# A decoder layer on one core: two programs joined into one, the first cross-attention scores issued between the last tiles of the projections, and each layer norm moved directly behind its output projection

## What was changed

Both programs become one block; the barrier, the second start of the engines and the second loading of `ident`, `masks` and the table set are gone. The semaphores of the self-attention that have reached their last count are used on from that count (`Tally`). The functions of `back` become generators: while the middle runs its last tiles, PE and DVE advance the lead by one use at a time as `AHEAD` says: three uses within `wo` of the last batch, three behind each of the four tiles of `q` of batches 2 and 3, 27 of the 31; the rest follow the middle. For this the middle uses only five PSUM banks from the last `wo` on, and the three score banks are left to the cross-attention. SP issues the gathers of groups 0 to 2, the values of batch 0 and the maxima of group 0 between its stores. In `MID`, `x1` of a batch stands right behind its `wo`, `v` of the last batch stands earlier, and `turn` of the last batch stands ahead of `qvar` of batch 2. Buffers move; `minima` has one buffer in place of two, with a wait for it; the last value tile is a tensor with a load of its own.

```diff
-    MID = (("c", 0), ("k", 0), ("c", 1), ("a", 0), ("v", 0), ("wo", 0), ("kvar", 0), ("x1", 0), ("k", 1), ("a", 1),
-           ("turn", 0), ("kvar", 1), ("c", 2), ("q", 0), ("wo", 1), ("v", 1), ("qvar", 0), ("x1", 1), ("c", 3),
-           ("k", 2), ("a", 2), ("turn", 1), ("kvar", 2), ("wo", 2), ("q", 1), ("v", 2), ("qvar", 1), ("x1", 2),
-           ("k", 3), ("a", 3), ("turn", 2), ("kvar", 3), ("wo", 3), ("q", 2), ("v", 3), ("qvar", 2), ("x1", 3),
-           ("turn", 3), ("q", 3), ("qvar", 3))
+    MID = (("c", 0), ("k", 0), ("c", 1), ("a", 0), ("v", 0), ("wo", 0), ("x1", 0), ("kvar", 0), ("k", 1), ("a", 1),
+           ("turn", 0), ("kvar", 1), ("c", 2), ("q", 0), ("wo", 1), ("x1", 1), ("v", 1), ("qvar", 0), ("c", 3),
+           ("k", 2), ("a", 2), ("turn", 1), ("kvar", 2), ("wo", 2), ("x1", 2), ("q", 1), ("v", 2), ("qvar", 1),
+           ("k", 3), ("v", 3), ("a", 3), ("turn", 2), ("kvar", 3), ("wo", 3), ("x1", 3), ("q", 2), ("turn", 3),
+           ("qvar", 2), ("q", 3), ("qvar", 3))
...
+    FIVE = mid_at["wo", B - 1, 0]
+    mid_bank = [i % 8 if i < FIVE else NS + (i - FIVE) % 5 for i in range(len(mid_keys))]
+    AHEAD = {("wo", B - 1, n): 1 for n in range(1, TT)}
+    AHEAD |= {(m, batch, j): 3 for m, batch in (("q", B - 2), ("q", B - 1)) for j in range(EC)}
...
 # PE
+    ahead = cross_tensor(pe)
     for key in mid_keys[NS:]:
         middle(*key)
+        for _ in range(AHEAD.get(key, 0)):
+            next(ahead)
+    for _ in ahead:
+        pass
...
 # DVE, within the walk of MID (the same behind each tile of "wo")
+    elif m == "q":
+        for j in range(EC):
+            for _ in range(AHEAD.get((m, batch, j), 0)):
+                next(ahead)
...
 # SP, within the walk of MID
+    if (m, batch) in (("turn", 1), ("v", B - 1), ("turn", B - 1), ("qvar", B - 2)):
+        next(ahead)
...
-nc.multi_engine_barrier(ENGINES, sems_to_clear=range(next(numbers) + 1, 256))
...
 # cross-attention, SP: what each next() issues
     sp.dma_start(key_rows[STACK:ROWS, :], t["key_rows"]).then_inc(rows_in.sem, DMA)
+    yield
     gather(0)
     gather(1)
-    sp.dma_start(ident[:, :], t["ident"]).then_inc(const_in, DMA)
-    sp.dma_start(masks[:, :], t["masks"]).then_inc(const_in, DMA)
+    yield
     load_v(0)
     gather(2)
+    yield
     bias(0)
+    yield
     gather(3)
     load_v(1)
     bias(1)
+    middle["all_stored"](sp)
...
 # cross-attention, DVE
+    MARKED = {4: 0, 7: 1, 19: 2, NLEAD - 1: 3}
-    for key in plan:
+    for n, key in enumerate(plan):
         if key[0] == "S":
             read(key[1])
+            if n in MARKED:
+                mark_keys(MARKED[n])
...
+            if n < NLEAD:
+                yield
...
-    minima = place(nc, "cross_minima", [2, 16, SEGMENTS], low)
+    minima = place(nc, "cross_minima", [16, SEGMENTS], 66 * KB)
...
+            if col == 0 and h:
+                dve.wait_ge(*maxima_done.at(h))
```

More of the change, by code:

```diff
@@ L59 @@
 WHOLE = 256.0
[L62 to L81, removed]
 class Banks:
@@ L114, in products_of_parts @@
     return mm
[L117 to L219, removed]
@@ L226, in place, with __init__, at @@
 def place(nc, name, shape, at, dt=F32):
     return nc.alloc_sbuf_tensor_at(name, [P, *shape], dt, offset=SBUF_START + at)
-def front(nc, t, scratch):
+class Tally:
+    def __init__(self, sem, had):
+        self.sem, self.had = sem, had
+    def at(self, count):
+        return self.sem, self.had + count
+CROSS_STEPS = (("T0", "S", "T1", "S", "sum", "p", "S"),
+               ("S", "T0", "T1", "S", "p", "N1"),
+               ("T0", "D", "S", "N2", "d", "T1", "S", "p", "S"),
+               ("T0", "T1", "S", "p"))
@@ L232, in front, with layer @@
+def layer(nc, t, scratch):
     KB = 1024
@@ L434, in front, with mid_taken, former_use, heads_stored @@
         rings3 = [ps[:, :] for ps in ps_s] + ring
+        FIVE = mid_at["wo", B - 1, 0]
+        mid_bank = [i % 8 if i < FIVE else NS + (i - FIVE) % 5 for i in range(len(mid_keys))]
+        AHEAD = {("wo", B - 1, n): 1 for n in range(1, TT)}
+        AHEAD |= {(m, batch, j): 3 for m, batch in (("q", B - 2), ("q", B - 1)) for j in range(EC)}
         def mid_tile(key):
-            return rings3[mid_at[key] % 8]
+            return rings3[mid_bank[mid_at[key]]]
         def mid_ready(eng, key):
-            eng.wait_ge(mid_full[mid_at[key] % 8], mid_at[key] // 8 + 1)
+            i = mid_at[key]
+            eng.wait_ge(mid_full[mid_bank[i]], mid_bank[:i + 1].count(mid_bank[i]))
+        def mid_taken(eng, i):
+            m, batch, j = mid_keys[i]
+            if m in ("k", "q"):
+                eng.wait_ge(centred_done, heads_at[m, batch, j] + 1)
+            elif m == "v":
+                eng.wait_ge(cv_done, kind_at["v"][batch, j] + 1)
+            elif m == "wo":
+                eng.wait_ge(z_done, TT * batch + j + 1)
+            elif m == "turn":
+                eng.wait_ge(y_lo_done, EC * batch + j + 1)
+            else:
+                eng.wait_ge(head_log, heads_at[m[0], batch, j] + 1)
+        def former_use(bank, i):
+            return max((n for n in range(i) if mid_bank[n] == bank), default=None)
+        def heads_stored(eng, batch, j):
+            for m in ("k", "q"):
+                i = heads_at[m, batch, j]
+                eng.wait_ge(head_out[i % RING], DMA * (i // RING + 1))
+        def values_stored(eng, batch):
+            for n in (TT - 1, TT):
+                i = kind_at["v"][batch, n]
+                eng.wait_ge(cv_out[i % 2], DMA * (i // 2 + 1))
+        def rows_stored(eng):
+            for n in range(2):
+                eng.wait_ge(x1_out[n], DMA * B // 2)
+        def all_stored(eng):
+            rows_stored(eng)
+            for n in range(2):
+                eng.wait_ge(cv_out[n], DMA * B * (TT + 1) // 2)
+            for n in range(RING):
+                eng.wait_ge(head_out[n], DMA * len(range(n, len(heads_at), RING)))
         def ring_tile(key):
@@ L449, in exp_done, with tally @@
             eng.wait_ge(turn_read, turn_at["exp", st, pair] + 1)
+        spent = [(raw_in[n], DMA * len(range(n, len(PIECES) + len(CENTRED), RAW))) for n in range(RAW)]
+        spent += [(each, 2 * DMA) for pair in x_in for each in pair]
+        spent += [(stack, 12 * DMA * NH // SLOTS) for stack in stack_in] + [(bias, 4 * DMA * NH // SLOTS) for bias in bias_in]
+        spent += [(w_hi_done, len(PIECES)), (w_lo_done, len(PIECES)), (x_hi_done, EC * B), (x_lo_done, EC * B),
+                  (trig_in, DMA), (lam_in, 5 * DMA), (lam_done, 4), (products_ready, NTURNS * B),
+                  (rotated_ready, NTURNS * B), (hi_done, NTURNS * B), (lo_done, NTURNS * B), (v_done, TT * B),
+                  (parts_out[0], DMA * NTURNS * B // 2), (parts_out[1], DMA * NTURNS * B // 2),
+                  (centred_w, len(CENTRED)), (centred_out, DMA * len(CENTRED)), (means_done, len(CENTRED)),
+                  (turned_hi, NH), (diff_done, NH // 2), (squares_done, NH // 2), (rms_done, NH // 2), (added, 4 * NH),
+                  (const_in, 2 * DMA), (consts_set, 1), (ones_set, 2), (w3_hi_done, len(PIECES3)),
+                  (w3_lo_done, len(PIECES3)), (consts3_in, 4 * DMA)]
+        spent += [(each, len(range(n, len(order), len(ring)))) for n, each in enumerate(ring_full)]
+        spent += [(each, DMA * len(range(n, len(PIECES3), 3))) for n, each in enumerate(w3_in)]
+        spent = iter(spent)
+        def tally(name):
+            again = next(spent, None)
+            return Tally(*again) if again else Tally(sem(f"cross_{name}"), 0)
+        cross_sync, cross_tensor, cross_scalar, cross_gpsimd, cross_vector = back(
+            nc, t, scratch, ps_s, ps_t, ps_o, ident, ones, m_hi, m_lo, masks, tally,
+            {"made": mid_ready, "taken": lambda eng, bank: mid_taken(eng, former_use(bank, len(mid_keys))),
+             "heads_stored": heads_stored, "values_stored": values_stored, "rows_stored": rows_stored,
+             "all_stored": all_stored, "heads_split": lambda eng: eng.wait_ge(head_lo, len(heads_at))})
         with nc.Block() as block:
@@ L635, in _ @@
                         load_c(0)
+                ahead = cross_sync(sp)
                 load_c(1)
@@ L656, in _ @@
                         load_c(3)
-                for n in range(2):
-                    sp.wait_ge(x1_out[n], DMA * B // 2)
-                    sp.wait_ge(cv_out[n], DMA * B * (TT + 1) // 2)
-                for n in range(RING):
-                    sp.wait_ge(head_out[n], DMA * len(range(n, len(heads_at), RING)))
+                for _ in ahead:
+                    pass
             @block.tensor
@@ L757, in middle_free @@
                     i = mid_at[key]
-                    if i >= 8:
-                        m, batch, j = mid_keys[i - 8]
-                        if m in ("k", "q"):
-                            pe.wait_ge(centred_done, heads_at[m, batch, j] + 1)
-                        elif m == "v":
-                            pe.wait_ge(cv_done, kind_at["v"][batch, j] + 1)
```

(25 more changed lines are left out.)

1737 lines of the change are left out of this document (869 added, 868 removed).

## The program it belongs to

```
x = layernorm(x + self_attention(x))            # 16 heads, difference of two softmaxes, RMS norm per head
q = head_norm(x @ Wq + bq); k = head_norm(y_main @ Wk + bk); v = y_main @ Wv + bv
k_dca, v_dca = the same from the last 16 context tokens with weights of their own
ctx = softmax(q k^T / sqrt(32)) v + softmax(q k_dca^T / sqrt(32)) v_dca
x = layernorm(x + ctx @ Wo + bo)
x = layernorm(x + down(silu(gate(x)) * up(x)))  # integer weights, 1408 hidden
```

## Baseline

| | |
|---|---|
| runs | 1504.91, 1506.96, 1514.49 us; median 1506.96 us |
| profiled execution | 1504.33 us; its trace spans 1502.5 us, mean granted clock 0.957 |
| busy over the span | PE 1345.6 us (90%), DVE 1009.2 (67%), ACT 785.3 (52%), POOL 692.4 (46%) |
| PE busy in 840 to 870 us, 870 to 890, 890 to 911 | 19.91 us of 30, 0 of 20, 18.15 of 21 |
| granted clock there | 0.65 to 1.00, 0.50 to 0.70, 0.50 |

### One profiled run, no edit

The page is one execution under the profiler, slowest core; times in us unless marked ns, Lnnn a source line. Parts: engine busy times, 40 slices in busy tenths (PEclk is TensorE's granted clock), DMA queues, the critical chain, the costliest instruction groups (busy, mean ns, idle before and its releaser), DMA issues. The chain is left out here.

```text
span 1502.5 us, 20030 instructions
## 1 busy us (share of the span) xinstructions
PE 1345.6 (90%) x6891; PEld 782.0 (52%) x6891; DVE 1009.2 (67%) x1603; ACT 785.3 (52%) x1036; POOL 692.4 (46%) x345
## 2 busy tenths in 40 slices
PE   8999988888888888888999649999998989999996
PEld 6877433333333333256777525444443468888885
DVE  7666677877877777726656458788886685444343
ACT  4321466666666666757557424667765524232332
POOL 4333366767676666722212113755664835601011
PEclk9999699999999999999999867999999999999999
DMA  7563122222222122045343366689774337010100
GB/s 270 196 244 124 47 61 71 84 80 72 86 79 70 53 64 88 23 157 192 139 174 144 120 181 166 168 224 256 207 222 135 120 127 288 1 57 0 57 23 34
DMA packets 94989, 184.15 MB, mean 123 GB/s; under 512 B 15396, under 2 KB 17956, under 8 KB 94376
## 3 DMA queue, kind: packets, MB, share of 16 engines
q1 hardware_dynamic: 94888, 182.83, 38.3%
HBM read 113.31 MB, written 68.42 MB: 121 GB/s over the span
## 5 line engine op out<-in xcount | busy, mean ns | idle before, releaser
L1164 DVE TENSOR_REDUCE self_neg_max<-self_ps_s 128x1 f32<-128x512 f32 x512 | 322.6, 682 | 114.3 <-PE self_ps_s L704 114.2
L924 ACT ACTIVATE self_probs<-self_ps_t 128x1024 f32<-128x1024 f32 x256 | 248.5, 1021 | 109.8 <-PE self_ps_t L727 107.0
L1067 POOL TENSOR_TENSOR self_partial<-self_probs 128x1024 f32<-128x1024 f32 x64 | 156.9, 2469 | 158.0 <-ACT self_probs L924 158.0
L704 PE MATMUL self_ps_s<-self_k_stack,self_q_stack 48*128 48x512 f32 x512 | 175.6, 444 | 38.7 <-DVE self_neg_max L1164 31.7
L2104 DVE TENSOR_REDUCE cross_minima<-cross_ps_s 128x32 f32<-128x512 f32 x256 | 161.1, 679 | 18.8 <-PE cross_ps_s L1720 15.2
L1899 ACT ACTIVATE cross_probs<-cross_ps_t 128x1024 f32<-128x1024 f32 x128 | 125.8, 1021 | 77.7 <-PE cross_ps_t L1742 76.2
L752 PE MATMUL self_ps_o<-self_probs,self_v 128*32 128x512 f32 x1024 | 140.6, 622 | 24.2 <-DVE self_first L1194 12.5
L1067 POOL TENSOR_TENSOR self_partial<-self_partial,self_probs 128x1024 f32<-128x1024 f32 x64 | 157.3, 2478 | 3.3 <-ACT self_probs L924 2.1
L704 PEld LDWEIGHTS self_ps_s<-self_k_stack,self_q_stack 48*128 48x128 f32 x512 | 77.4, 193 | 124.8 <-DVE self_neg_max L1164 114.2
L2035 POOL TENSOR_TENSOR cross_partial<-cross_probs 128x1024 f32<-128x1024 f32 x32 | 75.7, 2384 | 136.7 <-ACT cross_probs L1899 136.7
L113 PE MATMUL cross_ps_t<-f_y_hi,f_up_hi 128*128 128x512 f32 x352 | 137.4, 390 | 1.0 <-DVE f_y_lo L2178 0.5
(11 more groups left out here) (294 smaller groups left out, 2669.6 us busy)
## 6 DMA issues: line engine op xcount, KB each, us to landing
self_q_stack<-scratch_q SPq DMA_DIRECT2D x192, 64.0 KB, 2.2
self_k_stack<-scratch_k SPq DMA_DIRECT2D x192, 64.0 KB, 2.2
cross_q_stack<-scratch_cq SPq DMA_DIRECT2D x48, 256.0 KB, 4.9
cross_k_stack<-scratch_ck SPq DMA_DIRECT2D x48, 256.0 KB, 6.8
scratch_q<-parts SPq DMA_DIRECT2D x8, 1024.0 KB, 4.0
scratch_k<-parts SPq DMA_DIRECT2D x8, 1024.0 KB, 4.0
scratch_ck<-m_parts SPq DMA_DIRECT2D x16, 512.0 KB, 2.7
scratch_cq<-m_parts SPq DMA_DIRECT2D x16, 512.0 KB, 2.7
```

Source lines behind the costliest of these rows:

```text
L704: pe.matmul(bank[:, :], q_stack[rows, h % SLOTS, pair, n * P:(n + 1) * P], k_stack[rows, h % SLOTS, pair, :], start=True, stop=True).then_ ...
L924: act.activation(probs[:, st % PB, 2 * pair:2 * pair + 2, :], slot[:, :, :], ACT.Exp, scale=SCALE).then_inc(turn_read, 1)
L1067: pool.tensor_tensor(total, former if c == 1 else total, probs[:, st % PB, heads, :], ALU.add).then_inc(added, 1)
L1164: dve.tensor_reduce(neg_max[:, h % 2, col:col + 1], bank[:, :], AX_X, ALU.max, negate=True).then_inc(scores_read, 1)
```

## Forecast, written ahead of the run

The prediction took no single engine's work as the bound, but a serial chain at the seam between the two programs. Its terms, 30 + 4 + 4 + 3 - 2 = 39 us less, gave 1468 us, range 1455 to 1483.

## On the chip

Run time went down by 1.5%.

The changed kernel takes 1484.8 us (median of four runs, 1482.32 to 1486.99) against 1506.2 us: a ratio of 0.9846, 95% interval 0.9807 to 0.9885, 21.4 us less. I had predicted 1468 us, 39 us less, with 1483 as the upper end. The profiled execution took 1486.99 us, its trace spans 1485.2 us.

The account below looks back on a forecast made before the run.

Parts of the forecast that it names:

- The seam: Between the two programs, behind PE's last middle tile: about 11 us in place of 41.5, so 30 us fewer.
- The lead in the middle: 27 score uses within the middle: 10.2 us of PE waiting vanish, 6 us given back, net 4 us less.
- the way to a loss of everything: Rival: PE and DVE stall each other within every last projection tile, ending near 1515 us; slower was given 0.01.
- The early norms of batches 0 to 2: In the middle: layer norms placed earlier take small waits out of batches 0 to 2, some 4 us less.
- the clock: First steps behind the seam, at a granted clock of 0.58: a shorter idle time should return 3 us.
- the single buffer of minima: In the steps behind the seam: one minima buffer costs about 0.1 us per group, 2 us more.

## Review

### Why the prediction was wrong

The direction and the mechanism at the seam were right; two terms of the sum, both forecast at 4 us less, came out as more time. The main cause of the measured 21.4 us: the seam between the two programs, from the last tile of the middle to the first shifted score, shrank by 33.0 us, and the middle, into which its work and its loads were moved, grew by 11.0 us. Counted from the middle's first matmul, the first shifted score, with which the steady work behind the seam begins, came at 237.0 us in place of 259.0.

- **The seam (predicted 30 us less): right.** From the end of the middle's last variance tile to the first shifted score it was 41.6 us before and is 8.5 us now, 33.0 less. The gathers land while the middle runs, and four reads are left for DVE; the copy of key rows that I had also counted here comes behind the first shifted score.

- **The lead in the middle (predicted: 10 us of waiting vanish, 6 us are given back, net 4 us less): this is the step that failed.** The lead is the scores formed ahead of the first exponential, 27 of which now stand between tiles of the middle. From the transposes of batch 2 to the last variance tile it took 69.7 us before, 62.9 without the values of batch 3 that have moved ahead of it, and now takes 70.2 us: 7.3 us more in place of 4 less. With the lead taken out of the middle and all else kept, the last variance tile ended 16.4 us earlier, so the lead costs the middle about 16 us, not 6. The wait for the last norm did vanish; without the lead this stretch is 54.3 us, 8.6 less than 62.9.

  I had priced the lead as DVE's time (without the three copies of key rows, 1.22 us each, that go with it), to be hidden in DVE's idle times. But PE must make the scores too, about 0.23 us each where it runs at full clock, 6 us for 27; and PE then stands when DVE, in its own order, is still at the head norms: 4.91 us for the maxima of group 0, though the projections behind it could have run: their operands and their bank were free from 858.4 us on (DVE's and ACT's timelines), and PE stood from 864.97 to 870.03. The Trainium skill, page TensorE: Matmul & The Clock Gate, section Step-by-step: what each phase is for, says that matmuls stay in program order and only weight loads are pulled ahead; this trace agrees, with that 4.91 us.

  DVE was late there in part for the DMA queue: 2.85 us of its time went to the wait for a store of split queries. The tile of `q` behind the wait took 4.05 us where the next one took 2.75; the granted clock of the 5.94 us from 870.03 on was 0.61, between the levels of 1.2 and 2.4 GHz. Of the rest of the 16.4 us, 0.5 lie ahead of the lead and 1.4 are a longer stretch at a granted clock of 0.50 behind a wait that the kernel without the lead has too, so these are not shown to be the lead's; some 2 us were not traced. I had named PE and DVE stalling each other only as the way to a loss of everything, near 1515 us; such stalls came, 4.91 us the longest, but not in every tile.

  In the net the lead was worth 5.5 us of the 22.0 us by which the first shifted score came earlier (it stood at 242.5 with the lead alone taken out), and joining the programs with early gathers and the new order the other 16.5; what each of those three gave was not parted.

- **The loads in the middle (not in my sum).** I counted the gathers as free because engines had idle time; I did not look at what else was on its way. Two gathers of six loads of 256 KB went out just ahead of the stores of the split keys of batch 3. DVE stood 6.28 us for one of those stores, since the ring of three buffers was not free (6.36 us without the lead), while the DMA share was 1.06 from 818.8 to 832.8 us. Removing only PE's bank wait (eight PSUM banks kept for the last output projection) gained nothing, 1485.4 us: PE stood 5.67 us for DVE's reads in place of 5.62 us for a bank. Putting both gathers behind the stores as well gained nothing either, 1486.5 us: DVE's wait fell to 1.97 us, but PE then stood 8.18 us for the gather. With one gather early and the others later, on top of the eight banks, both waits were under 2 us and the first shifted score came 4.8 us earlier than in the changed kernel, which the runs alone (1481.1 us) do not part from it.

- **The early norms of batches 0 to 2 (predicted 4 us less): the wrong sign.** Up to the transposes of batch 2 the changed kernel needs 158.2 us where 154.5 would be the old pace, 3.7 us more. Putting the three norms back, and nothing else, brought that point 9.2 us earlier and the first shifted score 4.8 us earlier; the median was 1481.0 us, which the runs alone do not part from the changed kernel. With the norms back the point stood at 149.0, 5.5 us ahead of the old pace: the values of batch 3, moved ahead of the transposes, fill the 2.34 us for which PE had waited for the norm of batch 2, so this part of the new order gains; where the other 3.2 us come from was not traced. The waits for the norm that I wanted to remove were there, in PE's timeline of the kernel before:

```profile
698.60 1.06 PE L807 MATMUL self_ps_t<-self_ident,m_x_in 128*128 128x128 f32 x8 [2.65 <-DVE m_x_in L1296]
...
750.58 0.63 PE L807 MATMUL self_ps_s<-self_ident,m_x_in 128*128 128x128 f32 x4 [2.35 <-DVE m_x_in L1296]
...
799.96 0.63 PE L807 MATMUL self_ps_o<-self_ident,m_x_in 128*128 128x128 f32 x4 [2.34 <-DVE m_x_in L1296]
```

  But the norm placed earlier stands ahead of the head norms on DVE and ScalarE, and those delay the next batch's squares. In the changed kernel's timeline of PE the price shows behind it:

```profile
700.77 1.10 PE L1743 MATMUL self_ps_s<-m_squares,self_head_mean 128*128 128x512 f32 x2 [1.57 <-ACT m_squares L1915]
...
710.46 0.47 PE L91 MATMUL self_ps_t<-m_y_hi,w_hi 128*128 128x512 f32 x1 [4.42 <-DVE m_y_lo L2243]
...
758.64 2.04 PE L1743 MATMUL self_ps_t<-m_squares,self_head_mean 128*128 128x512 f32 x2 [4.54 <-ACT m_squares L1915]
```

  A part of it is one DMA: the 1 MB store of the normed rows of batch 1 now goes out ahead of 256 KB stores of values, and DVE waited 5.58 us for one of those. With that store issued behind them the wait was 1.54 us, but only 1.4 us of the 9.2 were won at the transposes of batch 2. The Trainium skill, page DMA: Bandwidth & Descriptors, section Queues, rings and completion order, says that a DMA's count in its semaphore lands only after every earlier write of the same DMA engine; the trace agrees with these 5.58 and 1.54 us. How the other 7.8 us divide between ScalarE, DVE and the stores of the other two norms was not tried.

- **The steps behind the seam (predicted 3 us less for the clock, 2 us more for the single buffer of minima).** From the first shifted score to the end it was 591.3 us before and 592.9 us now, 1.6 more; neither term can be read from that, since traces of variants of the changed kernel differ by as much. The granted clock of the first 13 us was 0.61 against 0.58: PE had stood 7.25 us just ahead of it, so hardly any clock came back. The variants lie at 591.0 to 592.1 with the same single buffer, so it costs nothing that these traces can show.

The terms as measured are -33.0 + 7.3 + 3.7 + 1.6 = -20.4 us in the two traces, against 21.4 us less in the medians; the middle's start, 3.0 us later in the trace of the changed kernel, is not the change's, since the code ahead of it is the same. Norms put back and gathers split (with eight banks) were each tried alone; whether their 4.8 us add up was not.

### What to carry to other kernels

Work that is moved into another stage's idle times is priced on every engine that it touches, and on the DMA queue that its loads share: here a lead that took 22.0 us out of the seam put 16.4 us into the stage before it. Removing a wait that PE shows can be worth nothing where PE's next work hangs on an engine that is itself late; look for what that engine waits for, here a store held up by prefetches. A small wait for a norm (2.3 us) can be cheaper than the order that removes it (9.2 us in the middle here, 4.8 at the first shifted score).

### What the runs showed of the hardware that I had not expected

Executions with the same code ahead of the middle reached the middle at 650.0 to 662.5 us. The mean granted clock of the stretch from 60 to 300 us goes with it: 0.92 in the trace that came latest and 0.96 in the one that came first (busy time by stretch, the runs with norms put back and with no lead in the middle):

```profile
60.00:300.00 240.00, 219.25 (x1073) 120.44 (x1073) 166.62 (x263) 105.38 (x126) 121.65 (x62) 0.92 0.34 109
```

```profile
60.00:300.00 240.00, 215.31 (x1098) 117.37 (x1097) 172.92 (x274) 111.03 (x133) 126.91 (x62) 0.96 0.36 113
```

In the same 240 us the second finished 1098 matmuls and the first 1073. What sets it was not tried. The times of whole runs go the same way: among the runs of the kernel before, the slowest (1514.0 us) had a mean granted clock of 0.952 and the fastest (1498.4 us) 0.960; that the stretch ahead of the middle makes this difference was not shown. Distances within a trace, counted from the middle's start, leave it out.
